# A two-layer graph network on one core: the last stage with features on partitions, and reordered work at three stage borders

**Profiler page.** One profiled execution on the slowest core, in us unless ns is written; L12 is line 12 of the kernel. 1 busy time (PEld: TensorE's weight loads), 2 busy tenths in 40 slices (PEclk: granted clock), 3 DMA queues, 4 the chain that ended last, 5 costly groups with the idle time before them and its releaser, 6 DMA issues. The chain is left out here.

```text
span 6221.6 us, 105124 instructions
## 1 busy us (share of the span) xinstructions
PE 5219.9 (84%) x23584; PEld 3327.1 (53%) x23585; DVE 4174.4 (67%) x9276; ACT 1938.0 (31%) x6955; POOL 2759.2 (44%) x2845
## 2 busy tenths in 40 slices
PE   7999996999999778889885888887878788878892
PEld 3444443555555355566563666666656666666440
DVE  3776775444444354444445988898989988889558
ACT  6211110000000033333332544444444444445211
POOL 0000007777777500000003777777777777777004
PEclk9999998999999989999997988889899989889996
DMA  3222226777777811111112555455555555557105
GB/s 118 87 87 81 90 80 205 210 210 210 210 210 210 172 48 47 48 48 43 46 44 64 137 136 136 128 134 132 133 134 135 136 135 133 131 130 133 31 0 158
DMA packets 316188, 740.08 MB, mean 119 GB/s; under 512 B 64236, under 2 KB 137964, under 8 KB 309548
## 3 DMA queue, kind: packets, MB, share of 16 engines
q0 software_dynamic: 163168, 497.60, 30.2%
q1 hardware_dynamic: 110444, 136.75, 8.8%
q10 hardware_dynamic: 42336, 103.38, 4.3%
HBM read 631.49 MB, written 105.98 MB: 119 GB/s over the span
## 5 line engine op out<-in xcount | busy, mean ns | idle before, releaser
L1110 POOL DMA_INDIRECT rowsE<-gat_rows,stageE x1856 | 1774.5, 956 | 646.9 <-issue 475.8
L649 POOL DMA_INDIRECT rowsB<-rel_rows,stageB x926 | 904.2, 977 | 1247.3 <-ACT stageB L636 947.2
L728 PE MATMUL p_sumB<-rowsB,hotB 128*128 128x512 f32 x1852 | 1015.8, 637 | 169.8 <-DMA rowsB<-rel_rows,stageB 131.0
L1297 PE MATMUL p_sE<-rowsE,hotE 128*128 128x260 f32 x3712 | 1056.1, 447 | 0.0
L1169 ACT ACTIVATE rowsE<-rowsE,weightE 128x65 f32<-128x65 f32 x3712 | 915.1, 335 | 5.2 <-issue 0.3
L1297 PEld LDWEIGHTS p_sE<-rowsE,hotE 128*128 128x128 f32 x3712 | 802.2, 224 | 164.7 <-issue 12.1
L551 PE MATMUL p_oA<-acc,hTA 128*128 128x512 f32 x1960 | 854.7, 593 | 0.0
L713 DVE TENSOR_TENSOR acc<-acc,p_sumB 128x513 f32 x463 | 319.6, 690 | 668.5 <-PE p_sumB L729 667.5
L551 PEld LDWEIGHTS p_oA<-acc,hTA 128*128 128x128 f32 x1960 | 367.9, 191 | 435.5 <-issue 435.5
L729 PEld LDWEIGHTS p_sumB<-ones,hotB 128*128 128x128 f32 x1852 | 353.9, 191 | 445.9 <-issue 445.9
L1023 POOL MEMSET parts<- 128x2352 bf16 x1 | 2.1, 2057 | 1186.8 <-POOLq L743 1186.8
(11 more groups left out here) (202 smaller groups left out, 6696.9 us busy)
## 6 DMA issues: line engine op xcount, KB each, us to landing
placeE<-local_rows SPq DMA_DIRECT2D x464, 128.0 KB
rel_rows<-acc ACTq DMA_DIRECT2D x49, 1024.0 KB, 3.9
rowsE<-gat_rows,stageE POOLq DMA_INDIRECT x1856
rowsB<-rel_rows,stageB POOLq DMA_INDIRECT x926, 3.7
gat_rows<-tableC ACTq DMA_DIRECT2D x98, 134.0 KB, 2.0
xinA<-in_x SPq DMA_DIRECT2D x49, 256.0 KB, 2.6
base_rows<-acc ACTq DMA_DIRECT2D x49, 256.0 KB, 4.2
xinC<-in_x SPq DMA_DIRECT2D x49, 256.0 KB, 3.5
```

Source lines behind the costliest of these rows:

```text
L649: nc.gpsimd.indirect_dma_start(out=rows[u][j][:], out_offset=None, in_=g["rel_rows"], in_offset=bass.IndirectOffsetOnAxis(ap=stage[:, u, j ...
L728: T.matmul(p_sum[:, v, 0:D], hot[:, v, j], rows[u][j][:], start=(j == 0), stop=(j == SG - 1))
L1110: nc.gpsimd.indirect_dma_start(out=rows[u5][:, t], out_offset=None, in_=g["gat_rows"], in_offset=bass.IndirectOffsetOnAxis(ap=stage[:, u5, ...
L1297: m = T.matmul(p_s[:, i, 0:TW], hot[:, v, i * SG + j], rows[w][:, i * SG + j, 0:TW], start=(j == 0), stop=(j == SG - 1))
```

**Old kernel.**

| what | value |
|---|---|
| median of 3 runs | 6227.65 us (6216.39 to 6243.91) |
| the profiled execution: time, span | 6223.36 us, 6221.6 us |
| busy share PE, DVE, ACT, POOL | 84%, 67%, 31%, 44% |
| DMA, mean over the span | 119 GB/s |
| stage F: first issue, end | about 5800 us, 6221.6 us |

**Reference program.**

```python
h = jnp.maximum(_layernorm(x), 0.0)
x = x + L0(h, src, dst, edge_type_4)   # per-type projections, mean over incoming edges, layer norms, FFN
h = jnp.maximum(_layernorm(x), 0.0)
fwd = gat_conv(h, src, dst, W_f, att_src_f, att_dst_f, bias_f)   # softmax over the edges of a node, 4 heads
bwd = gat_conv(h, dst, src, W_b, att_src_b, att_dst_b, bias_b)
combined = jnp.concatenate([fwd, bwd], axis=1)
fused = combined @ W_fuse + b_fuse
mean = jnp.mean(fused, axis=0)
var = jnp.mean(jnp.square(fused - mean), axis=0)
normed = (fused - mean) * jax.lax.rsqrt(var + BN_EPS) * bn_gamma + bn_beta
out = x + jax.nn.relu(normed)
```

**Change tried.** Stage F works on groups of four blocks. The combined heads are transposed and then projected with the weights as the stationary side, so that features lie on partitions and up to 512 nodes along the row. The biases are added as per-partition columns by ScalarE, the statistics over nodes are taken by VectorE's `bn_stats`, the scaling with relu is one ScalarE operation per group and feature chunk, and TensorE transposes the result back; VectorE adds it to the layer's input, which is read and stored in groups of 1 MB with a ring of five. GpSimd, the squares, the centring and the sums by matmul leave the stage.

In A the first norm stands ahead of the keys, the first block of x is loaded before the edges, the self weights are waited for in step 1, the first ten counts ahead of the steps are gone and each step counts twelve behind the copy of `hT` instead of nine ahead of it. In B `acc` is cleared from two zeroed PSUM banks, half by VectorE and the rest by ScalarE; the strips are made by one operation per step from step 8 on, and the unpacking of records for E, until now in D, follows from step 36 on.

```diff
 # A, VectorE
+            norm(0)
             dve.wait_ge(s_edge, 48)
...
-            for i in range(R + 1):
-                dve.wait_ge(s_w[i], 16)
-            for c in range(KD):
-                own = w[:, c, R * D + c * P:R * D + (c + 1) * P]
-                V.tensor_tensor(own, own, ident[:], ALU.add).then_inc(s_self, 1)
-            dve.wait_ge(s_bias, 32)
...
+                    if i == 0 and 0 < k < NB:
+                        norm(k)
+                    if i == 0 and k == 1:
+                        dve.wait_ge(s_w[R], 16)
+                        for c in range(KD):
+                            own = w[:, c, R * D + c * P:R * D + (c + 1) * P]
+                            V.tensor_tensor(own, own, ident[:], ALU.add).then_inc(s_self, 1)
+                        dve.wait_ge(s_bias, 32)
...
 # A, ScalarE
-            count(BURST)
...
-                    count(PER_STEP)
                 for n in back_at.get(k, []):
                     back(n)
...
                     S.copy(hT[:, u], p_t[:]).then_inc(s_hT, 1)
+                    count(PER_STEP)
...
 # B, ScalarE
+                if isinstance(k, int) and k == RING - 1:
+                    act.wait_ge(s_zeroed, 1)
+                    nc.scalar.copy(half(1), p_zero[:, 1].unsqueeze(1).broadcast_to([P, HALF // 512, 512])).then_inc(s_clear, 1)
+                    nc.scalar.copy(acc[:, 2 * HALF:NB * W1], p_zero[:, 1, 0:1].broadcast_to([P, REST])).then_inc(s_clear, 1)
...
 # B, VectorE
-            V.memset(acc[:, 0:NB * W1], 0.0).then_inc(s_add, 1)
+            V.memset(p_zero[:], 0.0).then_inc(s_zeroed, 1)
+            dve.wait_ge(s_zeroed, 1)
+            V.tensor_copy(half(0), p_zero[:, 0].unsqueeze(1).broadcast_to([P, HALF // 512, 512])).then_inc(s_add, 1)
...
+                d, n = (k - 8) // 8, (k - 8) % 8
+                if 0 <= d < 2:
+                    bits = in_order[:, d].bitcast(I32)
+                    if n == 0:
+                        link(V.tensor_scalar(part_int[:], bits, KEY_AT, P - 1, ALU.logical_shift_right, ALU.bitwise_and))
...
+                d, n = (k - 36) // 6, (k - 36) % 6
+                if 0 <= d < 2:
...
 # D, VectorE
-            for d in range(2):
-                unpack(V, link, bits[:, d], scratch[:], flag[:], bits[:, d], False, d * NPAD, g["local"][:, d])
 # F, VectorE (new)
+            for lo, hi in ((0, GB * H), (GB * H, NB * H)):
+                link(V.tensor_scalar(inv[:, :, lo:hi], heads[:, :, lo:hi, C], 1e-16, None, ALU.add))
+                link(V.reciprocal(inv[:, :, lo:hi], inv[:, :, lo:hi]))
+            for i in range(-1, NFULL + 1):
+                if i + 1 < NFULL:
+                    if i >= 1:
+                        dve.wait_ge(s_t, KD * i)
+                    for k in groups[i + 1]:
+                        V.tensor_tensor(comb[:, k % (2 * GB)].rearrange("p (d h c) -> p d h c", d=2, h=H),
+                                        heads[:, :, k * H:(k + 1) * H, 0:C],
+                                        inv[:, :, k * H:(k + 1) * H].unsqueeze(3).broadcast_to([P, 2, H, C]), ALU.mult).then_inc(s_comb, 1)
+                if i >= 1:
+                    real = min(len(groups[i - 1]) * P, N - groups[i - 1][0] * P)
+                    for f in range(KD):
+                        dve.wait_ge(s_fused, KD * (i - 1) + f + 1)
+                        V.bn_stats(stats[:, f, i - 1], fused(i - 1, f)[:, 0:real]).then_inc(s_stats, 1)
...
+            for k in range(NB):
+                dve.wait_ge(s_zT, k + 1)
...
+                V.tensor_tensor(mid[:, i % RING, j], p_t[:, k % KD], mid[:, i % RING, j], ALU.add).then_inc(s_y, 1)
 # F, ScalarE (new)
+                    for c in range(KD):
+                        act.wait_ge(s_t, KD * i + c + 1)
+                        if i >= 2:
+                            act.wait_ge(s_f, KD * (i - 1))
+                        S.activation(combT[:, i % 2, c, 0:n], p_t[:, c, 0:n], ACT.Identity, bias=cols[:, 0, c:c + 1]).then_inc(s_combT, 1)
+                if i >= 1:
...
+                        S.activation(fused(i - 1, f), p_f[:, f, 0:n], ACT.Identity, bias=cols[:, 1, f:f + 1]).then_inc(s_fused, 1)
...
+            for i in range(NFULL):
+                if i >= 3:
+                    store(i - 3)
+                for f in range(KD):
+                    S.activation(fused(i, f), fused(i, f), ACT.Relu, scale=scale[:, f:f + 1], bias=shift[:, f:f + 1]).then_inc(s_z, 1)
+            for i in range(NFULL - 3, NFULL):
+                store(i)
 # F, TensorE (new)
+                    for c in range(KD):
+                        if i >= 1:
+                            pe.wait_ge(s_combT, KD * (i - 1) + c + 1)
+                        for j, k in enumerate(groups[i]):
...
+                            t = T.transpose(p_t[:, c, j * P:(j + 1) * P], comb[:, k % (2 * GB), c * P:(c + 1) * P], ident[:])
...
+                    for f in range(KD):
+                        if q >= 1:
+                            pe.wait_ge(s_fused, KD * (q - 1) + f + 1)
+                        for c in range(KD):
+                            m = T.matmul(p_f[:, f, 0:n], wf[:, c, f * P:(f + 1) * P], combT[:, q % 2, c, 0:n], start=(c == 0), stop=(c == KD - 1))
```

More of the change, by code:

```diff
@@ L136, in program @@
             acc = sb(sums, "acc", [P, NB * 2 * TW])
+            node_room = sb(sums, "node_room", [P, COLS])
+            node_local = node_room[:].bitcast(BF16)[:, 0:2 * NTILE_UP].rearrange("p (d c) -> p d c", d=2)
             with ExitStack() as layer0:
@@ L142, in program @@
                 with ExitStack() as tables:
+                    ones = sb(tables, "ones", [P, P])
                     rel_idx = sb(tables, "rel_idx", [P, NTILE], I32)
@@ L148, in program @@
                 relational_nodes(nc, a, dict(locals()))
[L149 to L153, removed]
+            with ExitStack() as attention:
+                parts = sb(attention, "parts", [P, 2, NB, PARTS, 2 * H], BF16)
+                first = sb(attention, "first", [2 * H, NBATCH])
+                gat_scores(nc, a, dict(locals()))
+                gat_edges(nc, a, dict(locals()))
             fuse(nc, a, dict(locals()))
@@ L251, in sort_and_project @@
         s_rel_out, s_base_out = [s_rel0, s_rel1], [s_out0, s_out1]
-        NCONST = 9
-        FIRST, PER_STEP, BURST = [6, 12], 9, 10
+        NCONST = 8
+        FIRST, PER_STEP = [6, 12], 12
         units = sort_units()
@@ L306, in _ @@
             load(0)
+            for i, name in enumerate(("src", "dst", "edge_type_4")):
+                sp.dma_start(edge[:, i], a[name]).then_inc(s_edge, 16)
             load(1)
@@ L334, in _, with norm @@
             V.tensor_scalar(half_past[:], iota_row[:, 0:NB], -1.0, -0.5, ALU.mult, ALU.add).then_inc(s_half, 1)
+            def norm(k):
+                u = k % 2
+                dve.wait_ge(s_x[u], k // 2 * 16 + 16)
+                V.bn_stats(stats[:, u], xin[:, u]).then_inc(s_stats, 1)
+                dve.wait_ge(s_stats, k + 1)
+                if k >= 2:
+                    dve.wait_ge(s_h, k - 1)
+                dve.nop(nofuse=True)
+                V.bn_aggr(mv[:, u], stats[:, u]).then_inc(s_mv, 1)
+                dve.wait_ge(s_sd, k + 1)
+                V.reciprocal(rstd[:, u:u + 1], sd[:, u:u + 1]).then_inc(s_rstd, 1)
+                dve.wait_ge(s_rstd, k + 1)
+                V.scalar_tensor_tensor(shift[:, u:u + 1], mv[:, u, 0:1], -1.0, rstd[:, u:u + 1],
+                                       ALU.mult, ALU.mult).then_inc(s_shift, 1)
+            norm(0)
             dve.wait_ge(s_edge, 48)
@@ L592, in relational_edges @@
         p_sum = ps(ctx, "p_sumB", [P, RP, 1024])
+        p_zero = ps(ctx, "p_zeroB", [P, 2, 512])
         in_order = g["in_order"]
         part_int = sb(ctx, "part_intB", [P, COLS], I32)
-        flag = sb(ctx, "flagB", [P, COLS])
+        flag = part_int[:].bitcast(F32)
         place = sb(ctx, "placeB", [P, COLS])
-        place_bf = sb(ctx, "place_bfB", [P, 2, COLS], BF16)
-        before = [sb(ctx, "beforeB", [P, COLS]), flag]
+        place_bf = sb(ctx, "place_bfB", [P, COLS], BF16)
+        before = [g["node_room"][:], place[:]]
         sentinel = sb(ctx, "sentinelB", [1, P])
         s_hot, s_sum, s_add, s_stage = sems(ctx, "b_hot b_sum b_add b_stage")
+        s_clear, s_zeroed = sems(ctx, "b_clear b_zeroed")
         s_chain, s_sentinel, s_place, s_placed, s_before, s_fresh, s_local, s_strips = sems(
@@ L603, in relational_edges, with half @@
         s_rows = sems(ctx, " ".join(f"b_rows{i}" for i in range(RING)))
+        HALF = 24 * 512
+        REST = NB * W1 - 2 * HALF
         block = ctx.enter_context(nc.Block())
+        def half(i):
+            return acc[:, i * HALF:(i + 1) * HALF].rearrange("p (n c) -> p n c", c=512)
         @block.sync
@@ L665, in link @@
                 dve.wait_ge(s_chain, chain[0])
[L667 to L689, removed]
-            def strips(k):
[L692 to L697, removed]
+            def strips(k):
+                d, n = (k - 8) // 8, (k - 8) % 8
```

(225 more changed lines are left out.)

97 lines of the change are left out of this document (11 added, 86 removed).

**After the run.** Run time went down by 3.1%.

The median fell from 6232.77 to 6034.61 us, of four executions each (one more of before than in the table of before); the ratio is 0.9685 with a 95% interval of 0.9656 to 0.9715. The profiled execution fell from 6221.6 to 6028.2 us, 193.4 us. The first and last instructions of each stage in the two traces divide these.

| stage, up to | before us | after us | gain |
|---|---|---|---|
| A, first index copy of B | 943.0 | 932.0 | 11.0 |
| B, its last matmul | 1221.5 | 1206.2 | 15.3 |
| C, its last table copy | 1173.0 | 1174.3 | -1.3 |
| D, first index copy of E | 20.7 | 13.2 | 7.5 |
| E, first operation of F | 2441.3 | 2438.9 | 2.4 |

A forecast was written before the change was run, and what follows sets the result against it. Barriers make stage gains add; the last stage was bound by TensorE, then VectorE, with DMA the new limit in its finish. Last stage 132 plus borders 35: 6227.65 - 167 = 6061 us, range 6030 to 6098.

The forecast's parts named there:

- borders: Around the stage borders: first norm 13 us, clearing 10, strips 7 and unpacking 5 saved, sum 35 us.
- The projection: Last stage: TensorE-bound, drops the column-sum matmuls; 190 us, with a start 8 us earlier, 52 us saved.
- a start 8 us earlier: Last stage: projection starts 8 us earlier because only the weights and five small vectors are waited for.
- a granted clock of 0.50 in the new projection: Last stage, strongest way to end slower: the projection's 190 us would double, time about 6250 us; chance of slower 0.02.
- The middle: Last stage: 59 us of centring, squares and sums become some 7 us of operations on 128x4 columns, 52 us saved.
- The finish: Last stage's last window, 115.6 us and VectorE-bound: DMA engines become the limit, 28 us saved.
- 10 us before the first store: Last stage's last window: 10 us until the first store, besides 77 us of transfers.
- 20 MB at 260 GB/s: Last stage's last window: about 20 MB stay to be moved; at an estimated 260 GB/s they take 77 us.
- The first norm ahead of the keys: Stage A: first projection matmul, at 41.44 us behind keys and counts, expected at about 28, 13 us saved.
- The clearing: Stage B: the clearing of the sums, 21.01 us, is halved, 10 us saved.
- The strips: Window behind the clearing: TensorE idles 8.6 us under the strips, of which 7 us are counted as saved.
- Unpacking: Stage D: the twelve unpacking operations leave a chain that may also wait for a load, 5 us saved.

**Why the forecast was right, and by how much each step missed.**

The forecast was 6061 us, 167 us saved, in a range of 6030 to 6098; measured were 6034.61 us, 198 us saved. The direction and the mechanism were right, and nearly all that was missing lies in one term.

**The main cause.** The new last stage is the gain: with the old last stage put back and all else left as changed, the kernel took 6194 us, so that stage alone is worth 160 us, and the three borders together about 39. In the traces it went from 422.1 to 263.6 us: 50 us in the projection with its start, 55.5 in the statistics after it, 53 in the finish, which scales, adds and stores. A barrier stands before it and nothing follows it, so each microsecond saved there ends the run earlier.

**The projection, forecast 52 us saved, measured 50.** The forecast said that TensorE bounds it and that the sums by matmul go. Both hold: TensorE was busy for 233.9 of 236 us and is now busy for 186.45 of 186.50. The forecast's own terms, 236 to 190 us and a start 8 us earlier, add to 54 and not to the 52 that it wrote. The start gained about 4 us, not 8: the first projection matmul came 15.6 us after the stage's first issue before and 11.2 after. VectorE takes the reciprocals ahead of the first combination, one operation of 2.40 us in a chain that the forecast did not count. What the forecast feared most, a granted clock of 0.50 in the new projection, did not come: TensorE was busy throughout and 1.00 was granted, the higher of the two levels.

**The middle, forecast 52 saved, measured 55.5.** The forecast put 7 us in the place of 59 us of centring, squares and sums, and it became 3.5: four aggregations of 0.46 us, a table load, a square root and a few operations on 128x4 columns. The rest of the statistics, 52 operations on rows with 34.3 us of VectorE, runs under the projection, where TensorE is the limit.

**The finish, forecast 28 saved, measured 53: the mis-sized term.** The forecast took the finish from 115.6 to 87 us, by 10 us before the first store and 20 MB at 260 GB/s. It called the 260 an estimate, beside the DMA share of 0.72 at 213 GB/s before, and did not say from what; scaling that share to a full one gives 296. The engines then carried these lines, in 40 slices of the finish's 62.4 us:

```profile
DMA  0000069999899999999999999999999999998990
GB/s 0 0 0 0 0 255 365 379 310 256 252 400 403 407 407 412 404 411 408 410 406 414 406 410 411 398 404 410 410 408 408 410 410 407 408 408 344 393 376 16
DMA packets 10323, 20.49 MB, mean 328 GB/s; under 512 B 336, under 2 KB 336, under 8 KB 10320
```

The bytes were right (20.49 MB) and so was the wait before the first store, some 8 us of empty slices. The rate from the first transfer on was 379 GB/s in the mean and 400 to 414 in nearly all of the steady part, not 260. A row of the kernel before could have told it: while the weights were loaded, it moved 392 GB/s (length, busy us of PE, PEld, DVE, ACT and POOL, PEclk, DMA share, GB/s).

```profile
10.00:20.00 10.00, 0.00 (x0) 0.00 (x0) 6.60 (x14) 9.26 (x17) 0.00 (x0) 1.00 1.05 392
```

With 392 in place of 260 the forecast's own sum gives 61 us for the finish, and 62.4 were measured. The 213 GB/s of before were what VectorE asked for: it was busy for 108.9 of 115.6 us. When the new finish was given two more additions per block on VectorE, with ring and transfers untouched, it grew from 62.4 to 95.9 us and its mean rate fell from 328 to 214 GB/s. VectorE had been dearer than its operations, too. Its last step cost 1.49 us in the mean; the four of its 49 beside which GpSimd's scaling did not run took 0.69 us, and 42 of the other 45 took 1.52 to 1.73. Two timeline lines of the kernel before:

```profile
6112.55 0.69 DVE L1438 SCALAR_TENSOR_TENSOR yF<-yF,midF 128x512 f32<-128x512 f32 x1
...
6152.58 1.63 DVE L1438 SCALAR_TENSOR_TENSOR yF<-yF,midF 128x512 f32<-128x512 f32 x1
```

GpSimd's scaling ran from 6152.01 to 6153.66 under the second. That this overlap stretched it is read from the trace and was not tried by itself; the new stage has no GpSimd work and an addition of 0.68 us throughout.

What the rate needed here was bytes under way, not large transfers. With 256 KB transfers in the same ring the finish stayed at 62.6 us and 327 GB/s; with a ring of two groups in place of five the rate over the finish fell to 268 GB/s and it took 88.2 us. The forecast's 260 GB/s happens to be near that; its sum had no term for the ring. The Trainium skill, "DMA: Bandwidth & Descriptors", section Bandwidth, advises transfers of 1 MiB or more for three quarters of the peak; by that rule the finish with 256 KB transfers should have been slower, and here, with many in flight, it was not.

**The borders, forecast 35 saved, measured 35 in the profiled execution** (39 by the medians with the old last stage). The sum was right and its parts were not. That it met 35 so closely is in part chance: the attention stage, whose work is the same, took between 2433 and 2456 us in the six executions with the new borders.

- The first norm ahead of the keys: the first projection matmul came at 25.75 us, forecast 28, before 41.44. Of these 15.7 us 11.0 are left at the stage's end. TensorE idles 2.3 us of the first 100, waiting for the counts that now start later. Soon behind this wait, from 98.1 to 101.5 us, the granted clock is 0.50, the lower of its two levels, which by an estimate (half of 3.4 us) takes 1.7 of the remaining 2.4 us.
- The clearing: forecast 10, measured 16.9 at the first matmul of the summing, which came 31.7 us after the stage's first index copy before and 14.8 after. Of these 8.1 us are the memset of 21.01 us cut to a copy of 12.96. VectorE also began it 4.0 us sooner (before, it stood idle for 5.19 us ahead of the memset, and the trace shows no cause), and the first matmul came 0.5 us after it and not 5.2. For under the memset one gather of GpSimd took 26.53 us, and TensorE had to wait for rows when it was over; under the copy from PSUM eight gathers of 0.94 to 1.12 us were finished. With VectorE's half cleared by a memset again one gather took 12.67 us and the first matmul waited for rows. The Trainium skill, "SBUF — State Buffer", section "SBUF: two separate sides", says why such a thing occurs: GpSimd writes the descriptors of its gathers through a port pair that VectorE holds for the whole of some operations, fp32 copies within SBUF among them. The trace agrees in that these gathers end about 1 us after the memset. That a memset can hold a gather is what these runs show, and not that it does so by that port; under two memsets of 7.14 us in the attention stage no gather was held, and why is open.
- The strips (rows of keys for the attention stage) in steps of their own: forecast 7, measured 2.8 at best. From the first to the last matmul of the summing the five executions with the same code of that stage took 1191.4, 1183.3, 1186.2, 1183.6 and 1190.3 us, a mean of 1187.0, against 1189.8 in one execution before. The scatter is larger than the gain. Steps with an additional operation may not be free: in the changed kernel's profile 53 sums were done 150 us after the first matmul, against 56 before, though it had led by four after 30 us.
- Unpacking, the operations on the edge records that left the preparation stage: forecast 5, as a load might then have to be waited for, measured 7.5. The 9 us chain is gone, and VectorE does wait for such a load, 1.98 us.

**What to carry to other kernels.**

A rate beside a busy compute engine, at a DMA share below one, does not say how fast the DMA engines can go: look for the window of the same run with the highest rate (here 392 GB/s, against 213), and see that enough bytes are under way to reach it. A stage that stands last behind a barrier repays work that moves off its limiting engine in full, and a reduction over rows is best turned so that rows lie along the free dimension, where 34.3 us of VectorE hidden under the matmuls and 3.5 us behind them did what 59 us and the sums under the matmuls did. When GpSimd is gathering while a large buffer is cleared, look whether a gather ends with the memset, and if so clear from PSUM: here the first matmul came 4 us earlier for it, and the stage as a whole was not measurably shorter.

**What the runs showed of the hardware.**

- In the steady part of the finish the DMA engines carried 400 to 414 GB/s of mixed loads and stores with a ring of 5 MB and transfers of 1 MB, 390 to 410 with transfers of 256 KB. With a ring of 2 MB a steady part of 70 us had 303 GB/s, where 45 us with the ring of 5 MB had 393.
- The share of DMA time does not scale with the rate: 214 GB/s came with a share of 0.61 in the finish with added VectorE work, 213 GB/s with 0.72 before, and 328 GB/s with 0.87.
- While a VectorE memset of 12288 columns in SBUF ran (10.30 us), one of GpSimd's gathers took 12.67 us and ended 0.9 us after it; beside VectorE's copy of the same columns from PSUM (12.96 us) none took over 1.12 us. Not every memset does so: beside the second and third of three memsets of 7.14 us in the attention stage each gather took about 0.95 us.
